# Weight halves, a first norm and clearing transfers moved across the border of an attention and a network (one core)

### What is the reference?

```python
# first attention: x = x + gate * softmax(norm(x) k^T + bias) v,  16 heads of 8
# first network (weights w1, w2: 512x128; h1, h2: 512x512; w3: 128x512)
n = layernorm(x)
h = f(n @ w1.T * w1_s) * (n @ w2.T * w2_s)
h = g(h @ h1.T * h1_s)
h = g(h @ h2.T * h2_s)
x = x + gate * (h @ w3.T * w3_s)
```

### What does the change do?

The halves of h1 and h2 are made in eight pieces of 512 columns (`weight_halves`), put into the side work of the first attention at rank 3; what is not yet made when the network begins is made there. The first group's norm and turn become side work of rank 2 in the attention's loop, from step 20 on. The clearing transfers are issued one at a time, after the steps of the mixes, instead of all 17 at the network's start.

```diff
--- before.py
+++ after.py
@@ -133,6 +133,7 @@
         "f0_turn": lambda: (("pe", 440), ("act", 600)),
         "f0_up": lambda: (("pe", 1720), ("act", 690), ("dve", 760)),
         "halves": lambda: (("dve", 1200),),
+        "weight_halves": lambda: (("dve", 1200),),
         "f0_mix1": lambda: (("pe", 2750), ("act", 700)),
         "f0_mix2": lambda: (("pe", 2750), ("act", 700)),
         "f0_down": lambda: (("pe", 3450), ("act", 600)),
@@ -1033,6 +1034,19 @@
     begin0, run0, *_ = attention(A0, prep_ctx(A0, "sc_q0", True), finish_add(0))
     begin0()
 
+    t_halves = []
+
+    def weight_halves():
+
+        if "big" not in t_w:
+            return False
+        i, c = divmod(len(t_halves), 4)
+        t_halves.append(inc("dve", "weight_halved"))
+        do("weight_halves", i=i, c=c, need=t_w["big"], done=t_halves[-1])
+        return None
+
+    chain([weight_halves] * 8, 3)
+
     def clear_ks():
         for p in range(4):
             ks_free[p] = inc("pool", "clear_pool")
@@ -1040,7 +1054,29 @@
         vs_free[:] = [inc("pool", "clear_pool")] * 4
         do("vs_ones", q=None, need=None)
 
-    run0(lambda t: clear_ks() if t == 8 else None)
+
+    first_f0 = Step()
+
+    def f0_norm():
+        if x_done[3] == cut_of[3]:
+            return False
+        s = norm_in(("X", 0), 4, xs(0, 4))
+        first_f0["n"] = norm_out(s, ("nf", 0))
+        return None
+
+    def f0_first_turn():
+        u = use(misc(), "act")
+        do("f0_turn", need=first_f0["n"], use=u, free=None)
+        first_f0["nf"], first_f0["x"] = u.full, u.drained
+
+    def at_step(t):
+        if t == 8:
+            clear_ks()
+        if t == 20:
+            chain([f0_norm, f0_first_turn], 2)
+
+    cut_of = dict(x_done)
+    run0(at_step)
 
 
     def prep_x1(p):
@@ -1107,8 +1143,9 @@
         at_free = [None, None]
         hA_free = [None, None]
         fr = {"hB": None, "first": None, "nf": None, "tf": None}
-        xt, nt, hid, yt = {}, {}, {}, {}
-        do("zero_rows")
+        xt, nt, hid, yt = {0: first_f0["x"]}, {}, {}, {}
+        fr["nf"] = first_f0["nf"]
+        zeros = list(range(17))
         do("w3s_scale", need=(t_cols, t_tg), done=inc("dve", "w3s"))
         t_s3 = ("w3s", 1)
 
@@ -1132,6 +1169,10 @@
                 hid[g].append(halves(("first", m), ("rest", k, m), ("space", k, m), ub.drained, fr["first"], now0))
             fr["tf"] = ub.full
 
+        def zero_piece():
+            if zeros:
+                do("zero_rows", r=zeros.pop(0))
+
         def mix1(g):
             k = g % 2
             need, hid[g] = hid[g], []
@@ -1139,6 +1180,8 @@
                 u = use(bank(), "act")
                 do("f0_mix1", k=k, m=m, use=u, parts=tuple(need), weight=t_h1, free=(fr["hB"], start_w[0]))
                 hid[g].append(halves(("UR", 4 + m), ("HBr", 4 + m), ("HB", 4 + m), u.drained, fr["hB"]))
+                if g:
+                    zero_piece()
                 run_side(1)
             hA_free[k] = fr["first"] = u.full
 
@@ -1166,13 +1210,12 @@
             for j in range(4):
                 x_done[4 * g + j] = u.drained
 
-        n_(0)
-        t_(0)
-        t_h1 = halves(("h1", 0), ("h1", 1), ("w", "h1T"), now0, t_w["big"])
+        while len(t_halves) < 8:
+            weight_halves()
+        t_h1 = t_h2 = t_halves[-1]
         n_(1)
         up(0)
         t_(1)
-        t_h2 = halves(("h2", 0), ("h2", 1), ("w", "h2T"), now0, t_w["big"])
         mix1(0)
         for g in range(NG):
             if g + 2 < NG:
@@ -2272,6 +2315,13 @@
         v.wait_ge(v.step(e.tensor_copy(hi, raw)))
         v.done(e.tensor_tensor(lo, raw, hi.bitcast(F32), ALU.subtract), s.done)
 
+    def weight_halves(s):
+        (hi, lo), raw = (m.h1, m.h2)[s.i], m.wb["h1T" if s.i == 0 else "h2T"]
+        o = slice(512 * s.c, 512 * s.c + 512)
+        v.wait_ge(s.need)
+        v.wait_ge(v.step(e.tensor_copy(hi[:, o], raw[:, o])))
+        v.done(e.tensor_tensor(lo[:, o], raw[:, o], hi[:, o].bitcast(F32), ALU.subtract), s.done)
+
     def w3s_scale(s):
         v.wait_ge(s.need)
         v.done(e.tensor_scalar(col("w3_s"), col("w3_s"), tg[:, 4:5], None, ALU.mult), s.done)
@@ -2551,7 +2601,7 @@
 
     run_program(plan, dict(
         setup=setup, norm_in=norm_in, norm_out=norm_out, split=split, v_copy=v_copy, scores=scores, max_parts=max_parts, sums_clear=sums_clear,
-        sums_turn=sums_turn, x_add_otmp=x_add_otmp, x1_end=x1_end, halves=halves, w3s_scale=w3s_scale, f0_up=f0_up, f0_add=f0_add, f1_qk=f1_qk,
+        sums_turn=sums_turn, x_add_otmp=x_add_otmp, x1_end=x1_end, halves=halves, weight_halves=weight_halves, w3s_scale=w3s_scale, f0_up=f0_up, f0_add=f0_add, f1_qk=f1_qk,
         f1_end=f1_end, gate_logits=gate_logits, gate_pick=gate_pick, place=place, block_table=block_table, y_index=y_index,
         block_gate=block_gate, block_down=block_down, combine=combine, x_base=x_base, q_load=q_load, len_sums=len_sums, q_abs=q_abs, q_scale=q_scale,
         q_round=q_round, ends=ends, end_marks=end_marks, picks=picks, up_scale=up_scale, pick_rows=pick_rows, x3_add=x3_add, quant_in=quant_in,
@@ -2706,7 +2756,7 @@
 
     def zero_rows(s):
         zero = m.io["zero"].rearrange("a b -> (a b)")
-        for r in range(17):
+        for r in (s.r,):
             rows, n = m.tok_rows[ROWS * r:ROWS * (r + 1) if r < 16 else SPARE + 8 * BLK, :], 9216 if r < 16 else 8192
             a.e.dma_start(rows.rearrange("r d -> (r d)").rearrange("(a n) -> a n", a=32), zero[0:n].unsqueeze(0).broadcast_to([32, n])).then_inc(
                 a.sems["dma_zero"], 16)
```

### Where does the old version spend its time?

The page is one execution under the profiler, slowest core; times in us unless marked ns, Lnnn a source line. Parts: engine busy times, 40 slices in busy tenths (PEclk is TensorE's granted clock), DMA queues, the critical chain, the costliest instruction groups (busy, mean ns, idle before and its releaser), DMA issues.

```text
span 1918.0 us, 42559 instructions
## 1 busy us (share of the span) xinstructions
PE 1564.8 (82%) x14899; PEld 1041.1 (54%) x14902; DVE 1207.4 (63%) x3696; ACT 1032.6 (54%) x2171; POOL 672.4 (35%) x1156
## 2 busy tenths in 40 slices
PE   2889879999989998999897996777667779887544
PEld 0344457676656665544444665665344668776432
DVE  3788664534279998558676644455867532655767
ACT  1566633433247777635553564545455746576666
POOL 3665000200033333134553221733786410630540
PEclk9999989999969999869997998989667889998756
DMA  7667293300045554322122211365553222321100
GB/s 216 165 152 184 50 307 109 85 1 1 1 99 141 142 141 109 108 58 66 48 69 58 71 51 61 102 155 170 146 143 98 74 80 70 105 81 39 46 27 22
DMA packets 191505, 184.65 MB, mean 96 GB/s; under 512 B 26529, under 2 KB 174945, under 8 KB 189985
## 3 DMA queue, kind: packets, MB, share of 16 engines
q1 hardware_dynamic: 180560, 144.83, 28.2%
q10 hardware_dynamic: 2544, 20.32, 3.6%
q0 software_dynamic: 8192, 16.79, 3.0%
HBM read 119.67 MB, written 80.74 MB: 104 GB/s over the span
## 4 chain that ended last, share of the span: by engine, by line
PE 25%; DVE 10%; POOL 8%; issue 6%; ACT 5%; DMA 4%; SPq 2%; DVEq 1%; ACTq 0%; POOLq 0%
PE psb L1821 18%; PE psb L1820 3%; PE psb L1833 3%; POOL tok_rows L2798 3%; SPq L2871 2%; DMA K<-tok_rows 2%; DVE mneg L2230 1%; DMA Q<-sc_q 1%; POOL KS L2804 1%; DMA KS<-tok_rows 1%; DVE st L2187 1%; POOL WB L2804 1%; SPq L2948 0%; DVEq L2419 0%; POOL r L2857 0%
## 5 line engine op out<-in xcount | busy, mean ns | idle before, releaser
L2230 DVE TENSOR_REDUCE mneg<-psb 128x4 f32<-128x512 f32 (+1 forms) x576 | 381.2, 682 | 90.7 <-PE psb L1821 87.6
L2608 ACT ACTIVATE HB<-psb 128x512 f32<-128x512 f32 x384 | 218.6, 596 | 127.8 <-PE psb L1821 123.2
L1821 PE MATMUL psb<-Q,K 51*128 51x128 bf16 (+2 forms) x1664 | 238.8, 274 | 6.1 <-ACT HB L2608 3.6
L1821 PE MATMUL psb<-K,Q 48*128 48x128 bf16 (+1 forms) x1280 | 168.3, 234 | 81.8 <-DVE mneg L2230 36.2
L2827 POOL TENSOR_SCALAR rs<-mv 128x2 f32<-128x2 f32 (+1 forms) x88 | 20.0, 227 | 568.1 <-DVE mv L2190 565.9
L1821 PEld LDWEIGHTS psb<-K,Q 48*128 48x128 bf16 (+1 forms) x1280 | 97.6, 101 | 155.6 <-issue 76.7
L2608 ACT ACTIVATE HB<-psb,bias 128x512 f32<-128x512 f32 x192 | 126.1, 683 | 101.2 <-PE psb L1821 67.0
L1821 PEld LDWEIGHTS psb<-Q,K 51*128 51x128 bf16 (+2 forms) x1664 | 159.2, 126 | 31.1 <-issue 11.7
L1821 PE MATMUL psb<-KS,Q 48*128 48x128 bf16 x1024 | 143.1, 232 | 16.2 <-DVE mneg L2230 15.5
L1821 PE MATMUL psb<-HB,VA 128*9 128x128 f32 (+1 forms) x2560 | 140.5, 296 | 4.7 <-ACT OE L2613 4.4
L1821 PE MATMUL psb<-HB,VS 128*9 128x128 f32 (+1 forms) x2048 | 105.8, 280 | 0.1
(11 more groups left out here) (481 smaller groups left out, 3834.2 us busy)
## 6 DMA issues: line engine op xcount, KB each, us to landing
K<-sc_k SPq DMA_DIRECT2D x96, 192.0 KB, 3.5
Q<-sc_q SPq DMA_DIRECT2D x96, 192.0 KB
tok_rows<-in_zero ACTq DMA_DIRECT2D x16, 1152.0 KB, 31.1
sc_q<-comp SPq DMA_DIRECT2D x48, 192.0 KB, 2.1
K<-tok_rows SPq DMA_DIRECT2D x72, 128.0 KB, 2.1
vraw<-in_ctx SPq DMA_DIRECT2D x48, 128.0 KB, 3.6
sc_q<-comp SPq DMA_DIRECT2D x48, 128.0 KB, 2.1
KS<-sc_s SPq DMA_DIRECT2D x32, 192.0 KB
```

The costliest lines, as they stand in the source:

```text
L1821: return pe.e.matmul(out, w, x, start=start, stop=stop, skip_group_check=True)
L2230: t = e.tensor_reduce(m.mneg[:, s.b % 4, s.i * A.per:(s.i + 1) * A.per], PSB[s.use.bank].rearrange("p (h k) -> p h k", h=A.per), AX.X, ALU ...
L2608: a.done(act(m.HB[:, s.slot, :], PSB[s.use.bank], ACT.Exp, bias=bz), s.use.drained)
```

### What were the times without the change?

| | |
|---|---|
| Median of 3 runs | 1936.04 us (1927.85 to 1937.21) |
| Profiled execution, own time | 1919.83 us |
| Its span | 1918.0 us |
| Granted TensorE clock, mean | 0.892 |

### What happened to the run time?

The edit hardly moved the run time (+0.47%).

The changed kernel took 1931.67 us (median of 42 runs, 1918.80 to 1941.39) against 1921.25 us of the kernel before (median of 42 runs, 1910.34 to 1937.21). The ratio is 1.0047, with a 95% interval of 1.0031 to 1.0063: slower by about 9 us (6 to 12). The kernel before had stood at 1936.04 us, the median of three runs, when the prediction was made; over 42 runs its median is 15 us lower.

A forecast was written before the change was run, and what follows sets the result against it. The prediction took TensorE to be starved at the handover from first attention to first network, by VectorE's norm and ScalarE's 17 clearing transfers. Sum: -10.4 + 1 + 2 = -7.4 us, or 1928.6; predicted 1928 us, range 1916 to 1938.

The forecast's parts named there:

- The handover: First attention to first network: projection follows the last turn at about 239.7 instead of 250.14 us, 10.4 us off the path.
- The weight halves: 7.0 us of added VectorE work, expected mostly in its idle time from 20 to 40 us; charged 1 us.
- The norm in the loop: First attention's loop: VectorE waits 1.55 us or more for GpSimd, beside its own work and the turn's matmuls; charged 2 us.
- The way to the other side: Side work reshuffles the loop; halves, norm and GpSimd waits delay TensorE's scores: -10.4 + 15, 1941 us; slower by over 0.5%: 0.11.

The follow-up runs named there:

- both repairs: Changed kernel with the weight-half pieces behind the second pair's norm statistics and the loop's norm in two pieces, against the kernel before: ratio 0.9975 (0.9949 to 1.0001).

### Why was the prediction wrong?

The change makes the kernel slower by 0.47% (0.31 to 0.63%), about 9 us. The main cause is that the work put into the first attention delays it by more than the handover gains, the weight halves at its start above all. In the traces the attention starts 7.4 us late and loses 7.3 us more in one place of its loop; another 0.9 us is spread over the rest of it; the handover gives 9.6 us back; the sum, 7.4 + 7.3 + 0.9 - 9.6 = +6.0 us, is what every addition of the network shows. The larger part of it in the timed runs is the weight halves: with them alone the kernel took 0.41% longer (0.11 to 0.70%), some 8 us. Up to 752 us, in the second attention, the difference of the two traces stays between 5.5 and 7.0 us; later it moves between +7.9 and -3.1 us and is -2.4 at the last division, while a second trace of the kernel before ends 5.3 us behind the first. The largest single move, 5 us, lies between 1024 and 1050 us; from 997 to 1059 us the granted clock was 0.92 after and 0.81 before. So single traces do not carry the loss to the end, and the 3 us between the 6 here and the 9 of the timed runs are not traced.

As a check, late start plus longer loop minus gain at the handover, over 1921 us, gives an estimate for every kernel, without the 0.9 us and without other stretches at the lower clock: 1.0027 after the change (measured 1.0047, 1.0031 to 1.0063), 0.9999 with the halves behind the second pair's statistics (1.0007), 1.0014 with the norm in two pieces (0.9990, 0.9967 to 1.0012), 1.0024 with norm and turn back in the network (1.0040), 0.9982 with both repairs (0.9975), 1.0040 with the halves alone (1.0041). Four lie inside their intervals; the changed kernel and the one with the norm in two pieces lie just outside, on opposite sides, so the norm in one piece may cost more than its 7.3 us in the loop, by something that these traces do not show.

The number itself came out near by luck. 1931.67 us lies within the forecast range of 1916 to 1938 and close to 1928, but the forecast took 7.4 us off 1936.04, and the kernel before has a median of 1921.25: the base was 15 us too high, which hid that the change went the other way.

**The handover, forecast at -10.4 us, was right.** The first projection had stood 11.19 us behind the attention's last turn and now stands 0.91 behind it. Up to the second projection 9.6 us of this last; 0.88 us went to a wait of the first mix (the multiplication with h1) for its last part from VectorE. With norm and turn put back into the network alone, the handover kept 3.6 us of gain and lost 6.0, so the two causes that the prediction named, ScalarE's queue of 17 clearing transfers and the late norm, are both real. Two kernels that differ in the clearing transfers alone stand 3.0 us apart at the handover.

**The weight halves, charged with 1 us, cost 7.4 us. This step failed.** The prediction read VectorE's busy share (1.71 of 20 us) as room. The room was there, but VectorE took its instructions in the order of issue, and what stood in it decided. The planner put the first two pieces ahead of the second pair's norm statistics; the first piece waited 3.06 us for the weights' transfer, and the statistics started at 24.33 in place of 18.83 us. Statistics, splits, store and load of the first scores hang on that one after the other. With the pieces moved behind these statistics, and nothing else changed, the first scores were reduced at 43.37 us (48.23 after the change, 40.84 before). Three other kernels with the first two pieces ahead of the statistics waited 3.9 to 4.4 us for the weights, and their first scores came at 49.2 us, 8.3 to 8.4 late. The 2.5 us that stayed are contention: beside the pieces GpSimd's casts took 0.74 us in place of 0.40, and its splits 12.1 in place of 9.7. The Trainium skill, page "SBUF — State Buffer", section "Who interferes with whom", says that a VectorE instruction with two inputs in SBUF and a GpSimd instruction that reads SBUF, or a VectorE instruction in a two-port mode and GpSimd, exclude each other: the one issued first keeps the shared ports for its whole length. At the kernel's start the trace agrees in that both sides lose time: VectorE's `tensor_tensor` stretched from 0.69 to 1.04 us beside the splits while their casts stretched too. And the halves gave nearly nothing back: with them alone the kernel was 0.41% slower (0.11 to 0.70%) and the handover shorter by only 0.4 to 0.6 us, because ScalarE, not VectorE, held TensorE there: the first projection still waited 3.86 us for ScalarE's copy (4.37 before).

**The norm in the loop, charged with 2 us, cost 7.3 us. This size failed too.** The prediction counted a wait of 1.55 us from a place where GpSimd was idle, and took the output at its length there, 1.11 us. In the loop the wait was 2.09 us, since GpSimd first made the reciprocal root of another norm, and the output took 2.47 beside GpSimd's splits, which kept their usual 0.40 and 0.67 us; the score maxima of the running sequences stood behind both. TensorE idled 5.34 us and then lost some 2 us more (an estimate) at the lower clock. Made in two pieces, with other work between statistics and output, the norm cost 3.8 us and the kernel came to 0.9990 of before (0.9967 to 1.0012). What stays, 3.8 us, holds the added work in a loop where VectorE and TensorE are both nearly full, and 3.4 us at the lower clock; how it splits between them was not shown.

**The way to the other side had the right direction, but not the mechanism.** The prediction named it: the new side work reshuffles the loop and stands on the path of the scores with its waits behind GpSimd, 15 us against 10.4. It came out at 15.6 against 9.6, but by a late start and one stop, not by a reshuffled loop: in TensorE's order of the first attention only the new turn came in and one other turn moved. That 15.6 is near 15 is luck. The measured +0.47% falls just into the class "within 0.5%", which had the chance 0.47; "slower by over 0.5%", which had 0.11, is not shown and not out (the interval reaches 0.63%). The chance for the loss that was measured was thus not small; what was wrong is the forecast of a gain.

With both repairs the kernel came to 0.9975 of before (0.9949 to 1.0001). A gain is thus likely but not shown, and it is small, as 2.9 us of the late start and 3.7 us in the loop stay.

**Still open:** why the norm in two pieces gains some 11 us in the timed runs against the changed kernel, where the marks give 3.5; and whether the changed kernel meets more stretches at the lower clock in the first attention than the kernel before. The three traces in which TensorE fell to it for 10 us at a time between 90 and 140 us all had the pieces at the start, but three others with the pieces had none or a short one, and one of two traces of before had a short one. Clearing transfers alone were not run against the kernel before; their 3.0 us come from two kernels in which the halves were moved as well.

### What carries over to other kernels?

Before work is moved into an engine's idle time, look at what it waits for and at what stands behind it in that engine's order: a piece of 1 us that waits for a transfer holds everything behind it, and at a kernel's start that is the whole chain to the first result. Work that needs an answer from another engine in its middle belongs in a full loop as two pieces with other work between them. And a gain at a border counts only from the engine that holds the border: here taking 7 us off VectorE gave half a microsecond, and spreading the 17 transfers of ScalarE's queue, with the halves moved, gave 3.0.

### What did the runs show of the hardware?

TensorE's clock moved between executions with nearly the same work. Busy us by stretch, 90 to 140 us, of the kernel before, then of the kernel with the weight halves alone:

```profile
90.00:140.00 50.00, 43.17 (x645) 20.69 (x646) 42.81 (x120) 33.90 (x66) 33.91 (x59) 1.00 0.59 146
```

```profile
90.00:140.00 50.00, 43.67 (x596) 20.47 (x592) 39.41 (x110) 30.66 (x61) 29.23 (x49) 0.90 0.57 142
```

TensorE is busy 43.2 and 43.7 of 50 us, but one has the higher of its two levels (2.4 GHz) throughout, and the other fell to the lower one (1.2 GHz) for 10 us, which cost it 3.3 us (its divisions went from 11.2 to 14.5 us late across this stretch). A second trace of the kernel before has a mean of 0.97 there. TensorE's waits do not tell the executions apart: all eight traces, of every kernel here, have one wait of 1.55 us at the same place of the loop, at 111 to 122 us. In five of them the clock fell within 1 us of its end, for 3.4 us (a second trace of before, norm and turn back) or for 10 (statistics ahead of the pieces, both repairs, halves alone); in three it did not fall (the first trace of before, after the change, norm in two pieces).

The moment at which the clock first rose (told by a group of eight matmuls, 0.62 us at the lower level and 0.41 at the higher; the profile's rows print 1.00 ahead of it, where nothing is recorded), 74 us in the first trace of before, moved as well: in its second trace it rose at 70, fell at 73 and rose again at 76; it rose at 82 us after the change, with its later start, and at 86 us with the statistics ahead of the pieces, whose start was earlier, which cost 2.4 us. The Trainium skill, page "TensorE: Matmul & The Clock Gate", section "What's actually happening", calls the start-up of the clock run-variable. The two traces of the kernel before agree, and show the same in the middle of a loop. A late rise of 2.4 us and one stretch of 3.3 make an error of 2 to 6 us in a mark that lies behind them.
